# Two layers on eight cores: the projection's first chunk prepared inside the feed-forward's last chunk, and six places for key parts

### What is the reference?

```python
def reference(x, ...):
    x = layernorm(x + windowed_attention(x))          # 8 heads of 64
    x = layernorm(x + gelu(x @ w1 + b1) @ w2 + b2)    # feed-forward, 256 -> 1024 -> 256
    qkv = x @ W_qkv.T + b_qkv                         # 16 heads of 16, 4096 tokens
    x = layernorm(x + (softmax(q @ k.T/4 - slopes*abs(i-j)) @ v) @ W_out.T + b_out)
    return layernorm(x + fp4_feed_forward(x))
```

### What does the change do?

The normalising, turning and splitting of the projection's chunk 0 moves into the feed-forward. After the last hidden tile VectorE works out the inverse deviations of tiles 0 to 23, without ScalarE, and normalises four tiles; TensorE turns them between its last two second products; ScalarE rounds them, and VectorE subtracts ahead of its last four additions. The projection begins with the product of chunk 0, chunk 1 is turned after two of its four blocks, and the deviations of the last eight tiles come behind chunks 0 and 1. The places for stored parts become six, and what is read back is asked for three blocks after a chunk's last one and not one block after. The rest of the diff hands rooms over and counts the semaphores anew.

```diff
-PART_SLOTS = 4
+PART_SLOTS = 6
+HEADS_EARLY = TILES-2*TPC
...
+        if self.heads: self.turn_for_heads(pe)
         self.second_product(pe, CHUNKS-1)
+
+    def turn_for_heads(self, pe):
+        pe.wait_ge(self.heads_normed, TPC)
+        pe.wait_ge(self.x_low_ready, 2*CHUNKS)
+        for k in range(2):
+            for t in range(TPC):
+                mm = pe.transpose(self.p_turn[k][:, t*P:t*P+P], self.heads['normed'][:, 0, t, k*P:k*P+P], self.ready['ident'][:, :])
+        mm.then_inc(self.heads_turned, 1)
+    def round_x_for_heads(self, act):
+        act.wait_ge(self.heads_turned, 1)
+        act.wait_ge(self.h_ready, HIDDEN_TILES*CHUNKS)
+        for k in range(2): act.copy(self.heads['x_high'][:, 0, k, :], self.p_turn[k]).then_inc(self.heads_high, 1)
+    def normalise_for_heads(self, dve):
+        d = self.heads_deviation
+        dve.tensor_scalar(d['var'][:, :], self.moments[:, 0:HEADS_EARLY, 1], LN_EPS, None, ALU.add).then_inc(d['step'], 1)
+        invert_root_alone(dve, d, self.inv_dev[:, 0:HEADS_EARLY])
+        dve.wait_ge(self.h_ready, HIDDEN_TILES*CHUNKS)
+        for t in range(TPC):
+            dve.tensor_scalar(self.heads['normed'][:, 0, t, :], self.X[:, t, :], self.moments[:, t, 0:1], self.inv_dev[:, t:t+1],
+                    ALU.subtract, ALU.mult).then_inc(self.heads_normed, 1)
+    def split_x_for_heads(self, dve):
+        dve.wait_ge(self.heads_high, 2)
+        dve.wait_ge(self.h_low_ready, HIDDEN_TILES*CHUNKS)
+        for k in range(2):
+            dve.tensor_tensor(self.heads['x_low'][:, 0, k, :], self.p_turn[k], self.heads['x_high'][:, 0, k, :].bitcast(F32),
+                    ALU.subtract)
...
             if c < CHUNKS-1: self.split_x(dve, c+1)
+            if c == CHUNKS-1 and self.heads: self.normalise_for_heads(dve)
             self.add(dve, c-1)
             if c == 1: self.find_deviations(dve, 1)
+        if self.heads: self.split_x_for_heads(dve)
         self.add(dve, CHUNKS-1)
...
-                    if m == done+1:
+                    if m == done+3:
                         for n in range(PART_SLOTS): sp.wait_ge(stored[n], 16*stores_of(n, done))
...
-            turn(0)
+            if not begun: turn(0)
             for c in range(CHUNKS):
...
-                if c < CHUNKS-1: turn(c+1)
+                if c < CHUNKS-1 and not (begun and c == 0): turn(c+1)
                 for t in range(TPC):
+                    if begun and c == 0 and t == 2: turn(1)
...
-            take_root(act, deviation)
-            split_x(0)
-            split_x(1)
+            if not begun:
+                take_root(act, deviation)
+                split_x(0)
+                split_x(1)
             for c in range(CHUNKS):
                 if c == 0: act.wait_ge(ones_ready, 2)
                 for m in in_chunk(c):
+                    if begun and c == 0 and m == 2: split_x(1)
...
+                if begun and c == 0: take_root(act, deviation)
                 if c+2 < CHUNKS: split_x(c+2)
...
+            find_deviations()
+            if not begun:
+                invert_deviations()
+                normalise(0)
             normalise(1)
...
+                    if begun and c == 0 and t == 2:
+                        split_x(1)
+                        normalise(2)
                     if t < len(mine): split_block(mine[t])
...
                 if c+2 < CHUNKS: split_x(c+2)
+                if begun and c == 1: invert_deviations()
```

More of the change, by code:

```diff
@@ L1267, in feed_forward_rooms, with heads_rooms, sb @@
     return rooms
+def heads_rooms(nc, ctx):
+    def sb(name, shape, dt): return ctx.enter_context(nc.sbuf_tensor(name, shape, dt, allow_name_mangling=True))
+    return dict(normed=sb("normed2", [P, 2, TPC, DIM], F32), x_high=sb("h_x_high", [P, 2, 2, CHUNK], F32R),
+            x_low=sb("h_x_low", [P, 2, 2, CHUNK], F32R))
 def first_weights_room(nc, ctx):
@@ L1277, in __init__ @@
     def __init__(self, nc, ctx, D, X, sums, moments, inv_dev, weights, weights_loaded, tables_loaded, ready, first_weights,
-            rooms, banks):
+            rooms, banks, heads):
         def sem(name): return ctx.enter_context(nc.semaphore(name))
@@ L1289, in __init__ @@
         self.p_turn, self.p_h, self.p_y = banks
+        self.heads = heads
+        self.heads_normed = sem("b_heads_normed")
+        self.heads_turned = sem("b_heads_turned")
+        self.heads_high = sem("b_heads_high")
         self.next_loaded = sem("b_next_loaded")
@@ L1309, in __init__ @@
         self.aggregated = sem("b_aggregated")
+        self.heads_deviation = deviation_buffers(nc, ctx, "d2_early", HEADS_EARLY)
         self.deviations = [deviation_buffers(nc, ctx, f"d1_{n}", end-first) for n, (first, end) in enumerate(FFN_LOTS)]
@@ L1432, in activate_rest @@
         act.wait_ge(self.quartered, 1)
+        if self.heads: self.round_x_for_heads(act)
     def find_deviations(self, dve, lot):
@@ L1495, in feed_forward @@
         ffn = FeedForward(nc, ctx, D, X, sums, moments, inv_dev, weights, weights_loaded, tables_loaded, ready,
-                first_weights_room(nc, ctx), feed_forward_rooms(nc, ctx), banks)
+                first_weights_room(nc, ctx), feed_forward_rooms(nc, ctx), banks, None)
         block = ctx.enter_context(nc.Block())
@@ L1539, in stores_of, with project_heads @@
     return -(-(blocks-slot)//PART_SLOTS)
-def project_heads(nc, D, S, X, sums, moments, inv_dev, V_all, score_rows, parts, stored, ready, bound, clears):
+def project_heads(nc, D, S, X, sums, moments, inv_dev, V_all, score_rows, parts, stored, ready, bound, begun):
     with ExitStack() as ctx:
@@ L1549, in project_heads @@
         w_high, w_low, bq, quarter_bias, ident = (ready[n] for n in ('w_high', 'w_low', 'bq', 'quarter_bias', 'ident'))
-        normed = sb("normed2", [P, 2, TPC, DIM])
-        x_high = sb("h_x_high", [P, 2, 2, CHUNK], F32R)
-        x_low = sb("h_x_low", [P, 2, 2, CHUNK], F32R)
+        places = heads_rooms(nc, ctx)
+        if begun: places = begun
+        normed, x_high, x_low = (places[name] for name in ('normed', 'x_high', 'x_low'))
+        first = 1 if begun else 0
         whole = sb("whole", [P, 2, CHUNK])
@@ L1580, in project_heads @@
         bounded = sem("c_bounded")
-        deviation = deviation_buffers(nc, ctx, 'd2', TILES)
+        known = HEADS_EARLY if begun else 0
+        deviation = deviation_buffers(nc, ctx, 'd2', TILES-known)
         blocks = [(c, f) for c in range(CHUNKS) for f in ((0, 2, 1, 3) if c == 0 else (2, 3))]
@@ L1605, in _ @@
         def _(sp):
-            if clears: clear_released(nc, sp)
+            if begun: clear_released(nc, sp)
             sp.dma_start(head_sum[:, :], D['head_sum']).then_inc(head_sum_loaded, 16)
@@ L1629, in _ @@
             pool.wait_ge(ones_ready, 2)
-            pool.wait_ge(normed_ready, OWN_TILES)
+            if not begun: pool.wait_ge(normed_ready, OWN_TILES)
             pool.tensor_copy(X[:, 0:OWN_TILES, :], normed[:, 0]).then_inc(kept, 1)
@@ L1648, in turn @@
             def turn(c):
-                pe.wait_ge(normed_ready, TPC*(c+1))
-                if c: pe.wait_ge(x_low_ready, 2*c)
+                pe.wait_ge(normed_ready, TPC*(c+1-first))
+                if c > first: pe.wait_ge(x_low_ready, 2*(c-first))
                 for k in range(2):
@@ L1681, in norm @@
                 pe.matmul(p_norms[0:STRIP, :], head_sum[:, :], squares[:, n%2, :], start=True, stop=True).then_inc(norm_ready, 1)
-            turn(0)
+            if not begun: turn(0)
             for c in range(CHUNKS):
-                pe.wait_ge(x_low_ready, 2*(c+1))
+                if c >= first: pe.wait_ge(x_low_ready, 2*(c+1-first))
                 mine = in_chunk(c)
-                if c < CHUNKS-1: turn(c+1)
+                if c < CHUNKS-1 and not (begun and c == 0): turn(c+1)
                 for t in range(TPC):
+                    if begun and c == 0 and t == 2: turn(1)
                     if t < len(mine): features(mine[t], c, blocks[mine[t]][1])
@@ L1695, in split_x @@
             def split_x(c):
-                act.wait_ge(turned, c+1)
+                act.wait_ge(turned, c+1-first)
                 if c >= 2: act.wait_ge(v_ready, TPC*(c-1))
@@ L1733, in normalise @@
             def normalise(c):
-                if c >= 2: dve.wait_ge(turned, c-1)
+                if c >= 2+first: dve.wait_ge(turned, c-1-first)
                 for t in range(TPC):
@@ L1740, in split_x @@
             def split_x(c):
-                dve.wait_ge(x_high_ready, 2*c+2)
+                dve.wait_ge(x_high_ready, 2*(c-first)+2)
                 for k in range(2):
@@ L1767, in take_norm, with find_deviations, invert_deviations @@
                 dve.tensor_reduce(norms[0:STRIP, at:at+1], p_norms[0:STRIP, :], AX.X, ALU.max).then_inc(norm_taken, 1)
-            aggregate(dve, deviation, sums, moments, aggregated_before=TILES)
-            invert_root(dve, deviation, ((0, deviation['tiles'], inv_dev[:, 0:deviation['tiles']]),))
-            normalise(0)
```

(27 more changed lines are left out.)

### What does the profiler show before the change?

The page is one execution under the profiler, slowest core; times in us unless marked ns, Lnnn a source line. Parts: engine busy times, 40 slices in busy tenths (PEclk is TensorE's granted clock), DMA queues, the critical chain, the costliest instruction groups (busy, mean ns, idle before and its releaser), DMA issues. The chain is left out here.

```text
span 1027.7 us, 21748 instructions; the slowest of 8 cores (1005.5 to 1027.7 us)
## 1 busy us (share of the span) xinstructions
PE 940.5 (92%) x8683; PEld 695.7 (68%) x8683; DVE 615.4 (60%) x1298; ACT 605.7 (59%) x832; POOL 438.8 (43%) x500
## 2 busy tenths in 40 slices
PE   4769999999999999898999999699999999998583
PEld 3558888788888888777999999688522322434362
DVE  6877888877777777647655554578300090412684
ACT  2746666566666666546544444255678789896221
POOL 5646666566666665523030000144205554800241
PEclk9889999999999999989999999788888899999797
DMA  8100000000000030010000000048358643200000
GB/s 256 46 11 16 13 13 12 12 12 12 12 13 12 13 93 2 2 33 1 1 1 1 1 1 1 1 136 198 119 125 124 111 85 67 54 1 16 0 1 24
DMA packets 39965, 42.50 MB, mean 41 GB/s; under 512 B 10356, under 2 KB 33544, under 8 KB 39744
## 3 DMA queue, kind: packets, MB, share of 16 engines
q1 hardware_dynamic: 30928, 34.33, 12.8%
q0 software_dynamic: 8928, 6.70, 3.7%
HBM read 33.36 MB, written 7.60 MB: 40 GB/s over the span
## 5 line engine op out<-in xcount | busy, mean ns | idle before, releaser
L2627 ACT ACTIVATE probs<-scores 128x1536 f32<-128x1536 f32 x126 | 176.6, 1444 | 30.8 <-PE scores L2571 20.4
L657 ACT ACTIVATE f_probs<-pf_scores 128x768 f32<-128x768 f32 (+2 forms) x136 | 105.5, 776 | 137.2 <-PE pf_scores L557 135.5
L450 POOL TENSOR_TENSOR f_probs<-f_probs,seen 128x512 f32<-128x512 f32 x128 | 147.0, 1171 | 39.6 <-ACT f_probs L657 39.6
L557 PE MATMUL pf_scores<-queries_high,f_key_parts 128*128 128x384 f32 (+2 forms) x272 | 95.0, 352 | 19.3 <-ACT f_probs L657 12.8
L2593 PE MATMUL out_strips<-probs,V_all 128*32 128x512 f32 (+2 forms) x792 | 109.3, 622 | 0.0
L557 PE MATMUL pf_scores<-queries_low,f_key_parts 128*128 128x384 f32 (+2 forms) x272 | 90.7, 336 | 0.0
L580 PE MATMUL pf_out<-f_probs,f_values 128*32 128x128 f32 x3072 | 89.7, 273 | 0.0
L580 PEld LDWEIGHTS pf_out<-f_probs,f_values 128*32 128x32 f32 x3072 | 85.2, 110 | 5.5
L773 DVE TENSOR_TENSOR f_products<-pf_qk,f_turns 128x512 f32<-128x512 f32 x132 | 82.2, 683 | 7.8 <-PE pf_qk L501 7.6
L464 POOL TENSOR_TENSOR x_low<-x_whole,x_high 128x256 fp32r<-128x256 f32 x34 | 29.6, 871 | 125.1 <-issue 72.8
L1458 DVE TENSOR_TENSOR h_low<-hidden,h_high 128x512 fp32r<-128x512 f32 x64 | 60.5, 953 | 36.4 <-ACT h_high L1421 35.7
(11 more groups left out here) (306 smaller groups left out, 2495.3 us busy)
## 6 DMA issues: line engine op xcount, KB each, us to landing
k_parts<-parts SPq DMA_DIRECT2D x16, 384.0 KB, 3.8
key_rows<-k_parts SPq DMA_DIRECT2D x48, 128.0 KB, 6.3
f_turns<-in_turned SPq DMA_DIRECT2D x34, 128.0 KB, 2.1
X<-in_x SPq DMA_DIRECT2D x8, 512.0 KB, 10.3
ffn_weights<-in_w SPq DMA_DIRECT2D x2, 1024.0 KB, 9.1
query_rows<-q_parts SPq DMA_DIRECT2D x24, 64.0 KB
ffn_weights<-in_w_qkv SPq DMA_DIRECT2D x2, 512.0 KB, 8.8
key_rows<-in_kpos SPq DMA_DIRECT2D x8, 128.0 KB, 3.6
```

The lines of the kernel that those rows point to most:

```text
L450: pool.tensor_tensor(met, met, seen[:, side, table:table+1, :].to_broadcast([P, 4, P]), ALU.mult).then_inc(masked, 1)
L557: mm = pe.matmul(p_scores[:, head, q], keys[:, n%3, pair, head, :], queries[:, pair, head].rearrange("p s q -> p (s q)")[:, q], start=m == ...
L657: act.activation(probs[:, n%4, 2*pair:2*pair+2, slots[0]:slots[-1]+1, :].rearrange("p h s q -> p h (s q)"), p_scores[:, :, slots[0]*P:(slo ...
L2627: act.activation(probs[:, n%4, 0:(end-first)*BANK], scores[:, n%2, 0:end-first, :].rearrange("p a b -> p (a b)"), ACT.Exp).then_inc(exps_d ...
```

### How long did it take before?

| what | value |
|---|---|
| time, median of 3 | 1031.42 us (1030.63 to 1032.76) |
| profiled execution | 1029.58 us, its span 1027.7 us |
| spans of the cores | 1006.4, 1010.2, 1024.5, 1026.8, 1025.7, 1027.7, 1005.5, 1011.2 us |
| mean granted clock of the cores | 0.972, 0.969, 0.948, 0.942, 0.945, 0.941, 0.970, 0.964 |
| busy, slowest core (5) | PE 940.5, DVE 615.4, ACT 605.7, POOL 438.8 us |
| core 5, 635 to 650 us (feed-forward's end) | PE busy 15.00 of 15 us, clock 1.00 |
| core 5, 650 to 656 us | PE busy 0.31 of 6 us, clock 0.81 |
| core 5, 656 to 664 us | PE busy 5.13 of 8 us, clock 0.50 |
| core 5, 664 to 700 us (projection) | PE busy 35.36 of 36 us, clock 0.83; ACT 19.68 |
| core 5, 700 to 729 us (projection) | PE busy 29.00 of 29 us, clock 0.81; ACT 15.43 |
| core 0, 664 to 700 and 700 to 729 us | PE busy 34.73 of 36 and 26.68 of 29 us, clock 1.00 |
| core 5, 650 to 760 us, longest waits | ScalarE's write of `parts`: 13.8 us in 18 waits, released by PE's `p_qk` |

### What happened to the run time?

The kernel now needs 2.7% less time.

The changed kernel takes 1005.35 us (median of nine executions), beside 1032.14 us for the kernel before: a ratio of 0.9732, 95% interval 0.9715 to 0.9750, so about 27 us or 2.7% less. Two of the nine, of 1044 and 1122 us, had cores 0 to 3 at mean clocks of 0.91 to 0.94 and 0.81 to 0.83 and are not in the ratio. The profiled execution takes 1004.0 us.

A forecast was written before the change was run, and what follows sets the result against it. The prediction took TensorE to bound the kernel around the change, with only the seam empty. Removing 10.2 us, less what is given back, netted 6.5: 1031.4 - 6.5 = 1024.9 us, between 1020.0 and 1029.4.

The forecast's parts named there:

- The seam is removed: Between feed-forward and projection: the first product needs only the boundary, starting about 652.2 us instead of 662.4, 10.2 us removed.
- the turn of chunk 0: Inside the feed-forward: turning chunk 0 there costs TensorE about 1 us.
- The early deviations hold up the additions: Feed-forward's end: VectorE is busy until about 634.4 us, so TensorE stalls about 2.0 us for its bank.
- The net of the path: Feed-forward's end through projection: savings less what is given back, 6.5 us off the kernel's time.
- the turn of chunk 1: In the projection: this turn now comes behind the first product and costs about 1 us.
- the new order of work: Projection, chunks 0 and 1: VectorE splits chunk 1 and normalises chunk 2 between blocks, may cost 0.5 us.
- the first block at full clock: Projection's start: with TensorE idle only some 2 us, the first block avoids clock 0.50, worth about 0.8 us.
- The six places and later fetches bring nothing: Projection's stored parts: no gain on the slowest core, as ScalarE's write waited for products, never for a store.
- The clock: TensorE after the seam: its first block no longer runs at clock 0.50, worth about 0.8 us.
- the loss of the rest: Cores 2 to 5, without 12 us rest: 0.81 for some 40 us more, 8 us lost, about 1033 us; slower: 0.06.

### Why was the prediction right in its path and wrong in its size?

The main cause of the gain is TensorE's clock. With extra products alone in the empty seam, and nothing of the change, the kernel came from 1031.28 to 1010.88 us. In the kernel before, TensorE had two pauses, of 5.99 and 2.58 us, in the 12 us between the feed-forward and the projection. Its granted clock fell from 1.00 (2.4 GHz) to 0.50 (1.2 GHz), returned as the projection began, and on cores 2 to 5 dropped to 0.81 some 3 to 5 us later, until about 829 us. The kernel's time is that of its slowest core, so one such pair of cores sets it. Of the 27 us, 7 to 8 are the shorter path and about 19 the clock: core 0, at clock 1.00 after the seam in both kernels, gained 7.0 us from landmark to landmark, core 5 26.7.

- **The seam is removed: right.** The forecast was that the first product would start 7.2 us sooner (10.2 less 1.0 for the turn of chunk 0 and 2.0 for a stall). From the last product of the feed-forward's first matrix to the first of the projection it was 37.3 us before and 29.4 after, 7.9 less.
- **The early deviations hold up the additions: right, a little too large.** A stall of 2.0 us was forecast, 1.28 us was measured: VectorE was free at 633.6 us, not 634.4, since it began at 629.1 and not 629.4, and the four normalisings took 1.38 us and not 1.7.
- **The net of the path: right.** 6.5 us were forecast and core 0, which ran at clock 1.00 after the seam in both kernels, gained 7.0 us from landmark to landmark. The three terms that fall inside the projection, 1.0 us for the turn of chunk 1, 0.5 for the new order of work and 0.8 back for the first block at full clock, were to make it 0.7 us longer; on core 0 it took 56.4 us before and 56.8 after, 0.4 longer. No run parts the three.
- **The six places and later fetches bring nothing: right.** Alone they gave a ratio of 0.9996 (0.9981 to 1.0011), and the change without them took 1004.57 us.
- **The clock: wrong, and this is the step that failed.** The prediction counted the fall to 0.50 as a cost of 0.8 us for one block and left the 0.81 of the projection out of its sum, as if the change could not touch it; that term, put at nothing without a reason, was worth about 19 us. It even named the loss of the rest as the way to a slower kernel, at about 1033 us. The opposite came: the rest was what the 0.81 followed. On core 5 the stages after the seam gained 5.9 us in the projection and 13.5 us in the attention's scores, and on core 0 nothing (it took 0.4 and 0.6 us longer there). Over a whole execution cores held at 0.81 for such a stretch show a mean clock near 0.94 or lower, against 0.96 to 0.98 for the others, and they are low in pairs. On one chip every one of 25 executions with the seam left as it was had such a low pair (thirteen of the kernel before, twelve with only the six places and later fetches), but only one of nine without the rest (five with the seam filled by extra products, four with chunk 0 moved). So the seam's rest is the cause there. The reverse is weaker: a rest of 12.65 us put into the changed kernel was followed by a low pair in two of four executions, and the changed kernel without it, with the new places or the old, had low pairs in two of fifteen, which chance could give.

The direction, faster, was forecast from the path, and the path's 7 us came. The other 19 us were not foreseen.

What stood in the profile before: core 0 ran the very same projection at clock 1.00, its span and those of cores 1, 6 and 7 were 16 to 22 us shorter than core 5's, and the clock of the slow four was 1.00 for the 150 us of dense products ahead of the seam. A stage whose clock differs between cores doing the same work isn't bound to that clock, and the question is what happened where they part.

The Trainium skill, page "TensorE: Matmul & The Clock Gate", Part 1, describes a peak-current limiter that takes a die to 13/16 of the clock (81.2%) once a third core of it runs dense matmuls, and holds it while the load lasts. The level agrees with the 0.81 measured here. The rest of the rule agrees less: all eight cores made dense products at 1.00 from 600 to 650 us, it came to pairs of cores, in one execution to cores 0 and 1 alone, and it ended near 829 us while the attention's products went on at PE busy 8.00 of 8 us. Whole dies at about 0.8 did occur too, in two of thirteen executions of the kernel before, of 1131 and 1133 us. By that rule the change could not have lifted it, as it makes the load denser; the measurement decides.

What stays open is why the kernel before has a low pair in all thirteen executions on one chip and in nine of seventeen on another, and whether the rest matters on that other chip at all: with extra products in the longer of its two pauses the kernel before had a low pair in four of ten executions there. A rest in the changed kernel gave one in two of four executions at 12.65 us on the one chip, and in two of six on the other at 22.83 us. The kernel before has two pauses with a burst of turns between them; that difference was not taken apart. Nor is it shown which of the fall to 0.50, the return, and the meeting of several cores in it is decisive; that four cores came back at 662.0 to 664.0 us and all dropped at 667.1 to 667.5 us points at something common to them. The changed kernel itself was not run on the chip where the kernel before, without a low pair, takes about 1013 us; there the change may be worth only the path's 7 to 8 us, which is an estimate from core 0.

### What carries over to other kernels?

Look at the granted clock by stretch and by core before pricing a pause of TensorE. Here a pause of 12 us between two dense stages cost about 19 us on top of its length, since some cores came back to full clock and then ran at 0.81 for 161 to 162 us; compare a core that did with one that did not, over the same stage, to get the price. If the pause itself can't be removed, idle products in it are worth a try: here 32 products of 128x512 gained 20 us on one chip, while 18 of them in the longer part of the pause alone gained nothing on another. A stall of a microsecond on the way to closing such a gap (here 1.28 us) is a good trade against the 7.9 us by which the projection then starts sooner.

### What did the runs show of the hardware that was not expected?

- The clock of 0.81 comes and goes by pairs of cores (0 and 1, 2 and 3, 4 and 5, 6 and 7): in the kernel before, on one chip, thirteen executions had between one and four low pairs, and which ones changed from one execution to the next. The kernel's time hardly shows it, 1028 to 1032 us in eleven of the thirteen, as it is the slowest core's; each pair's own span does: about 1025 us and more against 1002 to 1011 us. The other two, of 1131 and 1133 us, had four or all eight cores at means of 0.80 to 0.86.
- The low clock started and ended within a microsecond for all cores that had it: at 667.1 to 667.5 us and 828.7 to 829.6 us on cores 2 to 5 of the kernel before, at 667.2 to 667.4 us and 828.4 to 828.6 us on cores 0 and 1 of the kernel with only the six places and later fetches. That is 161 to 162 us on each of the six, and the end lies in the middle of a stage.
- Its price differs by stage. The projection took 62.7 us against 56.4 on a core at full clock, so its 57.6 us at 0.81 (667.5 to 725.1) were about 12% longer for it. The attention's scores took 134.5 us against 120.0, but only 89 of them (739.7 to 828.9) were at 0.81, and these were about 19% longer. Both shares are estimates from core 5 and core 0 of the kernel before.
- It depends on the chip: with the same kernel, none of thirteen executions on one chip was without a low pair, and eight of seventeen on another were, where the kernel before then took 1010.2 to 1015.7 us.
- Half the clock outlasts the rest: with a rest of 12.65 us put into the changed kernel the first product of 512 columns took 0.79 us, against 0.47 us without, and the products stayed at 0.63 us, against 0.39, for about 5 us, until 671.9 us.
